# Attention steps of a vision tower: plain fp32 work gathered in two places on TensorE, and the reciprocal moved ahead of the output additions on VectorE

## What was changed

On TensorE, the transposes of the attention move behind the third projection, next to the sums of squares of odd steps; the scores move ahead of all output tiles, directly behind attend (and `keep_busy` in the first steps). On ScalarE the copies follow the new order of the projections, and the last one comes behind the exponentials in all steps. On VectorE, reciprocal and lambda scaling follow the row sum at once; the additions of tiles 0 and 1 come behind `ax_lo`, and those of tiles 2, 3 and 4 behind `row_max`. No instruction is added or removed.

```diff
--- before.py
+++ after.py
@@ -610,29 +610,25 @@
 
             def step(s, it=0):
                 if s + 1 < UNITS:
-                    project(s + 1, it, 0)
-                    project(s + 1, it, 1)
+                    for j in range(3):
+                        project(s + 1, it, j)
                 if 1 <= s <= UNITS:
                     attn_transpose(s, it)
-                if s + 1 < UNITS:
-                    project(s + 1, it, 2)
                 if s % 2 == 1 and s >= 3:
                     square_sums((s - 3) // 2, it)
                 if s + 1 < UNITS:
                     project(s + 1, it, 3)
                 if 1 <= s <= UNITS:
                     attend(s - 1, it)
+                if s <= 2:
+                    keep_busy(4, 6)
+                if s + 1 < UNITS:
+                    scores(s + 1, it)
                 if s >= 3:
                     if s % 2 == 1:
-                        output_tiles((s - 3) // 2, it, (0, 1))
+                        output_tiles((s - 3) // 2, it, (0, 1, 2))
                     else:
                         output_tiles((s - 4) // 2, it, (3, 4))
-                if s <= 2:
-                    keep_busy(4, 6)
-                if s >= 3 and s % 2 == 1:
-                    output_tiles((s - 3) // 2, it, (2,))
-                if s + 1 < UNITS:
-                    scores(s + 1, it)
                 if 1 <= s <= UNITS:
                     values(s - 1, it)
 
@@ -992,17 +988,13 @@
 
             def step(s, it=0):
                 if s + 1 < UNITS:
-                    proj_copy(s + 1, it, 0)
-                    proj_copy(s + 1, it, 1)
+                    for j in range(3):
+                        proj_copy(s + 1, it, j)
                 if 1 <= s <= UNITS:
                     attn_hi(s - 1, it)
-                if s + 1 < UNITS:
-                    proj_copy(s + 1, it, 2)
-                if s % 2 == 0 and s >= 1 and s + 1 < UNITS:
-                    proj_copy(s + 1, it, 3)
                 if 0 <= s < UNITS:
                     exponentials(s, it)
-                if (s == 0 or s % 2 == 1) and s + 1 < UNITS:
+                if s + 1 < UNITS:
                     proj_copy(s + 1, it, 3)
                 if s % 2 == 0 and s < UNITS:
                     hd = s // 2
@@ -1374,22 +1366,18 @@
                 adding = s >= 3
                 if 0 <= s < UNITS:
                     row_sum(s, it)
-                if adding:
-                    add_tiles(hd, it, tiles[0:1])
-                if 0 <= s < UNITS:
                     row_reciprocal(s, it)
-                if adding:
-                    add_tiles(hd, it, tiles[1:2])
-                if 0 <= s < UNITS:
                     lambda_scale(s, it)
                 if 1 <= s <= UNITS:
                     ax_lo(s - 1, it)
                 if adding and s % 2 == 1:
-                    add_tiles(hd, it, [2])
+                    add_tiles(hd, it, tiles)
                 if s == 0:
                     weigh_first()
                 if s + 1 < UNITS:
                     row_max(s + 1, it)
+                if adding:
+                    add_tiles(hd, it, [2] if s % 2 == 1 else tiles)
                 if 1 <= s <= UNITS:
                     o_lo(s - 1, it)
```

## What the kernel has to compute

```python
A1 = einsum('bhqd,bhkd->bhqk', Q1, K1) * scaling
A2 = einsum('bhqd,bhkd->bhqk', Q2, K2) * scaling
attn = softmax(A1) - lam * softmax(A2)
O = einsum('bhqk,bhkd->bhqd', attn, V)
O = O / sqrt(mean(O * O) + EPS) * rms_scale * (1 - LAMBDA_INIT)
h = layernorm(h + O.transpose(...).reshape(B, N, H * 2 * dh) @ Wo.T)
```

## Where the time went without the edit

| what | value |
|---|---|
| time, median of 3 runs | 322.79 us (322.09 to 323.26) |
| the profiled execution | 322.67 us, its span 320.9 us |
| busy share of the span | TensorE 94%, weight loads 90%, VectorE 70%, ScalarE 52%, GpSimd 47% |
| chain that ended last | TensorE 77%, VectorE 12%, DMA 4% |
| 102 to 124 us, two steps of the attention | TensorE 21.98 of 22.00 us, VectorE 14.00, ScalarE 12.64, GpSimd 14.97, granted clock 1.00 |

### Its profile

How to read it: one execution, slowest core, us unless ns; L and a number is a source line. 1 busy time by engine, 2 the same in 40 slices (tenths; PEclk the granted TensorE clock), 3 DMA queues, 4 the chain that set the end, 5 groups by cost and what they waited for, 6 DMA issues and landing times.

```text
span 320.9 us, 6544 instructions
## 1 busy us (share of the span) xinstructions
PE 302.3 (94%) x2273; PEld 288.9 (90%) x2273; DVE 224.1 (70%) x535; ACT 165.6 (52%) x369; POOL 151.9 (47%) x167
## 2 busy tenths in 40 slices
PE   7898989999999999999999999999979999999873
PEld 7888979999999999999999999888968999999861
DVE  2988586776567665676687856788759888884335
ACT  3753647555565555655546441556426777663200
POOL 2372327755767567675664656327402432232204
PEclk9999999999999999999999999999999999999967
DMA  7921797070520605205055001004411222210142
GB/s 251 305 103 50 200 301 257 8 265 0 178 97 6 266 0 172 98 8 196 1 178 216 2 0 36 0 2 151 137 43 36 78 70 71 80 52 34 49 149 74
DMA packets 17816, 33.85 MB, mean 106 GB/s; under 512 B 2780, under 2 KB 11548, under 8 KB 16764
## 3 DMA queue, kind: packets, MB, share of 16 engines
q1 hardware_dynamic: 16572, 30.21, 29.0%
q0 software_dynamic: 1216, 3.28, 2.7%
HBM read 26.91 MB, written 6.57 MB: 104 GB/s over the span
## 4 chain that ended last, share of the span: by engine, by line
PE 77%; DVE 12%; DMA 4%; issue 2%; POOL 2%; SPq 1%; ACT 1%; POOLq 0%; DVEq 0%
PE ps L419 18%; PE ps L421 15%; PE ps L420 15%; PE ps L831 7%; PE ps L550 7%; PE ps L521 5%; PE ps L573 3%; PE ps L429 3%; DMA region<-in_x 2%; PE ps L820 2%; DMA ygot<-result_scratch 1%; PE ps L535 1%; PE ps L784 1%; DVE bns L1212 1%; POOL rstd L1782 1%
## 5 line engine op out<-in xcount | busy, mean ns | idle before, releaser
L1899 POOL DMA_INDIRECT result_scratch<-yrow,slot x16 | 18.5, 1155 | 55.8 <-DVE yrow L1705 55.8
L419 PE MATMUL ps<-hT,qks 128*128 128x288 f32 x128 | 39.8, 311 | 0.0
L923 ACT ACTIVATE oT<-ps,cst 128x288 fp32r<-128x288 f32 x32 | 16.0, 501 | 43.2 <-PE ps L421 43.2
L420 PE MATMUL ps<-hT,qks 128*128 128x288 f32 x128 | 37.7, 295 | 0.0
L421 PE MATMUL ps<-hT,qks 128*128 128x288 f32 x128 | 37.7, 294 | 0.0
L923 ACT ACTIVATE qkT<-ps 128x288 f32<-128x288 f32 x64 | 26.0, 412 | 20.7 <-PE ps L421 20.7
L1815 POOL TENSOR_TENSOR prob<-prob,rsum 108x648 f32<-108x648 f32 x15 | 19.1, 1270 | 35.1 <-DVE rsum L1319 35.1
L1331 DVE SCALAR_TENSOR_TENSOR hx<-ps,rinv,hx 128x256 f32<-128x256 f32 (+1 forms) x40 | 19.2, 480 | 15.4 <-PE ps L421 11.2
L1655 DVE TENSOR_TENSOR weu<-we,weu 128x704 fp32r<-128x704 f32 x32 | 27.4, 890 | 0.6
L419 PE MATMUL ps<-weu,xcol 128*128 128x352 f32 x64 | 24.9, 389 | 0.9 <-DVE xcol L1682 0.9
L419 PE MATMUL ps<-os,oT 128*128 128x256 f32 (+1 forms) x80 | 24.5, 306 | 0.0
(11 more groups left out here) (204 smaller groups left out, 945.6 us busy)
## 6 DMA issues: line engine op xcount, KB each, us to landing
we<-in_wexp SPq DMA_DIRECT2D x8, 1088.0 KB, 5.7
qk_raw<-in_wqk SPq DMA_DIRECT2D x8, 512.0 KB, 7.0
slot_scratch<-zero SPq DMA_DIRECT2D x1, 2064.0 KB, 11.4
xrow<-slot_scratch SPq DMA_DIRECT2D x16, 129.0 KB, 2.1
v_raw<-in_wv SPq DMA_DIRECT2D x8, 256.0 KB, 2.8
o_raw<-in_wo SPq DMA_DIRECT2D x8, 256.0 KB, 3.2
region<-in_x SPq DMA_DIRECT2D x4, 384.0 KB, 6.4
r<-in_w SPq DMA_DIRECT2D x5, 256.0 KB, 2.8
```

Of the source, the lines that this page charges most:

```text
L419: nc.tensor.matmul(o, lhs[0], rhs[0], start=first, stop=False)
L420: nc.tensor.matmul(o, lhs[0], rhs[1], start=False, stop=False)
L923: return nc.scalar.activation(o, i, ACT.Copy, scale=scale)
L1899: G.indirect_dma_start(ys_dram, bass.IndirectOffsetOnAxis(slot[:, j:j + 1], 0), yrow[:, j % 3, :], None, bounds_check=2 * TOK + SLOTS - 1) ...
```

## Expected

The prediction took TensorE to bound the attention. It summed 1.6 us from fewer returns to fp32r and 1.3 us from the even steps' stall to 2.9 us of 322.8, forecasting 319.9 us, range 318.4 to 321.9 us.

## On the chip

Change in run time: -0.63%.

The changed kernel took 321.21 us (median of 5 runs, 319.94 to 321.77) against 323.1 us of the kernel before (5 runs, 322.09 to 324.03): a ratio of 0.9937, 95% interval 0.9912 to 0.9963, 1.9 us less. On another occasion, ten more runs of the same kernel gave 0.9986, interval 0.9966 to 1.0006. The two intervals just miss each other, so the size of the gain has to come from the traces.

A forecast was written before the change was run, and what follows sets the result against it.

The forecast's parts named there:

- TensorE bounds the attention: Attention steps: TensorE busy 21.98 of 22.00 us in two steps, so only its own order or short stalls could pay.
- The stall's size: Even steps, scores to values: values waits for axT behind the last output tile's addition; 0.21 us in six steps, 1.3 us.
- The returns to fp32r: TensorE, steps 3 to 14: each return from plain fp32 to fp32r costs 0.09 us; 18 taken away give 1.6 us.
- What was called free: VectorE's additions of tiles 2 to 4 move behind the row maximum at no price, by the slacks read.
- a slack of 0.15 us: Even steps: scores directly follows attend, while ScalarE copies the last projection only after the exponentials, with 0.15 us to spare.
- the loss that the prediction feared: Chains or later additions 0.6 us late in each of twelve steps: 7 us, 327 us; slower by over 0.3%, chance 0.06.
- the first term: TensorE, steps 3 to 14: 18 fewer returns from plain fp32 to fp32r at 0.09 us each, 1.6 us saved.

## Afterwards

### Why the time came out as it did

**The main cause.** The attention is worked in steps, and TensorE bounds it. In even steps of the kernel before, VectorE added the last output tile before it scaled by lambda and wrote the low parts of `axT`, and the product with the values started 0.2 us late for want of them. With the reciprocal and the scaling ahead of the additions that wait is gone: even steps 4 to 10 fell from 9.17 to 8.95 us. With VectorE's order alone and TensorE's untouched they fell to 8.93, so this wait is the gain of the even steps. The six even steps together gained 1.8 us. In step 13 a new wait of 0.65 us took part of it back; over twelve steps 1.25 us remained, and the runs showed 1.9 us less in one comparison and 0.5 us in another.

**What bounds.** The prediction said that TensorE bounds the attention, so that only its own order and short stalls could pay. That was right, and that a stall can hide from the busy time as well: the row of the first values matmul had no idle time, but scores to values took 1.22 us in even steps and 1.01 in odd ones.

**The stall's size.** Forecast 0.21 us in each of six even steps, 1.3 us in all. Measured 0.22 us in steps 4 to 10, 0.35 in step 12 and 0.54 in step 14, where the transposes behind it waited 0.2 us less as well. This term held, and came out larger in the last two.

**The returns to fp32r.** This is the step of the prediction that failed: that each return, the first fp32r matmul behind plain fp32 work, costs 0.09 us, and that 18 of them taken away give 1.6 us. It took the 0.22 us behind the first fp32r matmul, 0.09 more than usual, as the price, and did not look at the other side of the boundary. There the last fp32 record is followed after only 0.03 us, where inside the block the distance is 0.06 to 0.1. In the odd step, with two returns fewer, the third projection and values became 0.08 us shorter each, but transposes, sums of squares, attend and scores, now joined in pairs, 0.03 to 0.05 us longer each: 10.93 to about 10.90 us. With the six groups of scores matmuls dealt between the output products, 40 more returns stood in steps 4 to 12, and those steps took only 0.4 to 0.5 us more. From the start of scores to the end of a step, where these returns are, it took 4.94 us in odd steps and 4.13 to 4.14 in even ones, against 4.95 to 4.97 and 4.09 to 4.13 without them: a return cost nothing that can be measured. The 0.4 us came from the first matmul of the third projection, which in odd steps was followed 0.1 us later than usual, though fp32r work and no plain fp32 work stood ahead of it. The Trainium skill, in "TensorE: Matmul & The Clock Gate", section "Step-by-step: what each phase is for", says that one matmul's drain overlaps the next one's fill. The traces agree in kind: scores' records last 0.25 us and start about 0.1 us apart. For a price one has to add the distances on both sides, and this holds for a change of number format too.

**What was called free.** The prediction gave scores in even steps a slack of 0.15 us behind ScalarE's copy of the last projection. The slack was larger: the copy ended at 113.62 us and scores started at 114.21, 0.59 us later, and in the other even steps it was 0.26 (step 14) to 0.59 us. So the loss that the prediction feared in each of twelve steps did not come. But the same chain broke in step 13, which the prediction did not look at. There VectorE is 3.2 us later because of weight splits between steps 12 and 13, ScalarE's copy stands behind the exponentials, and scores waited 0.65 us for it; with the copy put ahead of the exponentials in that step alone, the wait went (attend to scores 1.94 to 1.29 us) and twelve steps took 119.26 us instead of 119.88. "PSUM — Partial Sum Buffer" of the Trainium skill, section "Engine vs sequencer instructions", calls the queues of ScalarE, VectorE and GpSimd strictly first in, first out; this trace agrees, as the copy, whose projection ended at 162.79, ran only at 164.12, behind exponentials that waited until 163.47.

**What the gathering on TensorE was worth.** Nothing as a saving of returns. With TensorE's and ScalarE's new orders alone the kernel took 334.09 us, 3.2% more than before, since values then stood directly behind the tile whose addition held up `axT`. With VectorE's order alone the kernel gained nothing either (ratio 1.0024), though its even steps did: step 13 grew from 11.06 to 12.45 us, because tile 2's product waited 1.40 us for tile 0's addition, which had moved behind `axT`, and step 14 from 9.44 to 10.25. With scores ahead of the output tiles TensorE has 1 us of other work before it comes to them, and VectorE that much longer for its additions. This is what TensorE's order buys: 0.08 us in each odd step (most of it in the output block, 2.40 to 2.34 us) and most of the loss in steps 13 and 14, which took 22.7 us together with VectorE's order alone, 20.6 with the whole change and 20.5 before. With VectorE's order in all steps but those two, and TensorE untouched, the kernel took 322.12 us beside 322.27 for the whole change.

**The sum.** 1.6 + 1.3 = 2.9 us was forecast, 319.9 us. With the first term, the 1.6 us of the returns, at 0 and 0.65 us lost in step 13, the terms give 0.6 us; the rest of the measured 1.25 us is 0.14 more than forecast in step 12, 0.33 more in step 14 (9.44 to 8.90 us), and 0.13 in the odd steps. The measured 321.21 us lay inside the range of 318.4 to 321.9 us, but by its width and some luck and not by the sum: the ratio of the second occasion, 0.9986, would put 322.79 us at 322.3, outside the range and within 0.3% of no change.

### What to carry to other kernels

On a full engine, compare the lengths of equal blocks in neighbouring steps: a stall too short to leave idle time shows as 1.22 us against 1.01. Before an oddly long distance between two starts is priced, add the distances on both sides of it; here the other side gave back what the first had lost. And check a reordering in the one step where another job shares the engine, as the weight splits do here: an order that is free in ten steps cost 0.65 us in one, and half of the change alone cost 1.4 us there.

### What was not expected of the hardware

In the first profiled execution of the changed kernel, and not in the second, the granted clock fell behind the attention. Busy times, granted clock (the column behind POOL) and DMA in four stretches, first execution, then second:

```profile
203.00:206.00 3.00, 2.96 (x25) 2.88 (x25) 1.72 (x6) 2.28 (x4) 0.55 (x2) 1.00 0.00 0
206.00:208.00 2.00, 2.00 (x18) 1.95 (x18) 1.66 (x10) 1.33 (x2) 0.00 (x0) 0.81 0.03 8
208.00:210.00 2.00, 2.00 (x10) 1.86 (x9) 1.79 (x17) 0.34 (x1) 1.18 (x1) 0.50 0.00 0
210.00:212.00 2.00, 2.00 (x28) 1.72 (x27) 0.87 (x5) 1.89 (x4) 0.00 (x0) 0.83 0.00 0
```

```profile
204.00:207.00 3.00, 2.88 (x24) 2.80 (x24) 1.70 (x7) 2.19 (x4) 0.63 (x2) 1.00 0.00 0
207.00:209.00 2.00, 2.00 (x20) 2.00 (x20) 1.66 (x11) 1.43 (x2) 0.00 (x0) 1.00 0.04 8
209.00:211.00 2.00, 1.56 (x14) 1.27 (x13) 1.79 (x18) 0.40 (x1) 1.18 (x1) 1.00 0.00 0
211.00:213.00 2.00, 2.00 (x29) 1.92 (x30) 1.49 (x10) 1.73 (x3) 0.00 (x0) 1.00 0.00 0
```

The same program, with TensorE busy for 2.96 and 2.88 of 3 us ahead of it, was granted 0.50 of the clock in one stretch, the 1.2 GHz level, and full speed in the other execution. From the first matmul of the next layer, at 203.70 us in the first, to the end the first took 116.25 us and the second 115.62. Whether the stretch cost these 0.6 us, half of the change's effect, is not shown: the kernel with the copy moved in step 13 had such a stretch too, 0.50 from 208 to 210 us, and took 115.37 us there. So did those with the scores dealt between the output products (210 to 212 us) and with the orders of TensorE and ScalarE alone (219 to 221 us), while the kernel before and the two with TensorE's order untouched show none there. Their number is too small to say that TensorE's order brings it on. The two spans, 319.9 and 320.4 us, hold such differences; the steps, which lie ahead of them, do not.
